# Item 1's second norm copied ahead of exponentials; TensorE reordered around the fourth score group; fourth tap product in the wait for the residual

## The edit

On VectorE the fourth tap product (t = 3) goes ahead of item 0's residual, behind a wait for GpSimd's adds of item 0; the second half of the similarity weights is copied before item 0's second norm is applied; item 1's linear attention runs before tile 0's lists, not between their halves; in `largest_sums(1)` item 1's second norm is applied before the strikes instead of after them. On ScalarE item 1's second norm is copied before `exp_unchosen(0)` and `exp_chosen(1)`, and `exp_all(0)` moves behind the last tanh group. On TensorE the window products of tile 3 are spread differently, the images of batch 9 go ahead of `scores(0)`, and the residual product, the second half of the similarity weights and the bias of item 1 go between `scores(2)` and `scores(3)`. The building of `later` on GpSimd moves behind the norms. Some `stay_busy` calls change.

```diff
--- before.py
+++ after.py
@@ -377,9 +377,6 @@
             ln_pow(HALVES[1])
             for b in range(0, WIN):
                 window_adds(b)
-            link(nc.gpsimd.memset(later[:], 1.0))
-            nc.gpsimd.affine_select(out=later[:], in_=later[:], compare_op=ALU.is_gt, fill=0.0, base=-(NT - P),
-                                    pattern=[[1, 2 * NT - P]], channel_multiplier=-1).then_inc(s["later_ready"], 1)
             ln_pow(HALVES[0])
             for b in range(WIN, NBAT):
                 window_adds(b)
@@ -430,6 +427,9 @@
                 return nc.gpsimd.tensor_tensor(out[:, t % 2], src[:, t % 2],
                                                crec[:, t % 2].unsqueeze(2).to_broadcast([P, PH_HEADS, NC_]), ALU.mult)
 
+            link(nc.gpsimd.memset(later[:], 1.0))
+            nc.gpsimd.affine_select(out=later[:], in_=later[:], compare_op=ALU.is_gt, fill=0.0, base=-(NT - P),
+                                    pattern=[[1, 2 * NT - P]], channel_multiplier=-1).then_inc(s["later_ready"], 1)
             pair_sums(0)
             pair_sums(1)
             chosen_less_largest(0)
@@ -731,10 +731,11 @@
             weighted_images(4)
             dve.wait_ge(s["far_ready"], 1)
             far_v = dve.value_load(far[0:1, 0:1], min_val=0, max_val=1)
+            dve.wait_ge(s["wsum_ready"], WIN * TPB)
+            tap_product(3)
             with dve.If(far_v > 0):
                 far_all_shifts(0, 4)
             residual(0)
-            tap_product(3)
             ticket = linear_attended(0)
             weighted_images(5, lambda: norm_apply(ticket, t_b[:], HALVES[0]))
             weighted_images(6)
@@ -757,14 +758,14 @@
                 far_all_shifts(1, 0)
             similarity_weights(0)
             residual(1)
+            similarity_weights(1)
             ticket = attended(0)
-            similarity_weights(1)
             norm_apply(ticket, t_a[:], HALVES[0])
             dve.wait_ge(s["ln_T"], norm_tiles(2, 0) + TPB)
             nc.vector.tensor_copy(xlT[:, 0:TOK], bank(T2_BANK[0])[:, 0:TOK]).then_inc(s["xlT0_ready"], 1)
-            item1 = {}
-
-            def lists(t, after_first=None, between=None):
+            ticket = linear_attended(1)
+
+            def lists(t, after_first=None):
 
                 topv = top[:, t % 2].rearrange("q p h k -> q (p h) k")
                 if t >= 2:
@@ -775,16 +776,14 @@
                 for r in range(2 * PH_HEADS):
                     if r % PH_HEADS == 0:
                         p = r // PH_HEADS + 1
-                        if between and p == 2:
-                            between()
+                        if after_first and p == 2:
+                            after_first()
                         if t == 0:
                             dve.wait_ge(s["sim_psum"], p)
                         else:
                             dve.wait_ge(s["sim_ready"], 2 * (t - 1) + p)
                     last = nc.vector.max(topv[:, r, 0:8], src[r])
                 link(last)
-                if after_first:
-                    after_first()
                 for r in range(2 * PH_HEADS):
                     last = nc.vector.match_replace(simr[:, r, :], topv[:, r, 0:8], src[r], NEG)
                 last.then_inc(s["sim_used"], 1)
@@ -802,11 +801,11 @@
                 for h in range(PH_HEADS):
                     last = nc.vector.max(top2[:, t % 2, h, 0:8], c[:, h, :])
                 link(last)
+                if between:
+                    between()
                 for h in range(PH_HEADS):
                     last = nc.vector.match_replace(candr[:, h, :], top2[:, t % 2, h, 0:8], c[:, h, :], NEG)
                 link(last)
-                if between:
-                    between()
                 for h in range(PH_HEADS):
                     last = nc.vector.max(top2[:, t % 2, h, 8:16], candr[:, h, :])
                 last.then_inc(s["top2_ready"], 1)
@@ -837,8 +836,7 @@
                 nc.vector.tensor_tensor(hw[:, tokcols(t)], bank(PWT_BANKS[t % 2])[0:NC_, tokcols(t)], hgel[:, tokcols(t)],
                                         ALU.mult).then_inc(s["hw_ready"], 1)
 
-            lists(0, lambda: norm_apply(item1["linear"], t_b[:], HALVES[1]),
-                  lambda: item1.update(linear=linear_attended(1)))
+            lists(0, lambda: norm_apply(ticket, t_b[:], HALVES[1]))
             lists(1)
             largest_sums(0)
             strike(0)
@@ -1172,17 +1170,17 @@
             tanhs(4)
             tanhs(5)
             tanhs(6)
+            tanhs(7)
             exp_all(0)
-            tanhs(7)
             scores_exp(1)
             act.wait_ge(s["gc_psum"], 1)
             nc.scalar.activation(gcomb[:], bank(6)[:, 0:C], ACT.Copy)
             nc.scalar.activation(cbrow[:], bank(6)[0:1, C:2 * C], ACT.Copy).then_inc(s["value_weights_ready"], 1)
             exp_all(1)
             exp_chosen(0)
+            normed_copied(2, 1)
             exp_unchosen(0)
             exp_chosen(1)
-            normed_copied(2, 1)
             sim_copy(2)
             sim_copy(3)
             exp_unchosen(1)
@@ -1372,14 +1370,18 @@
                 pe.wait_ge(s["dcn_ready"], n + 1)
                 mm(bank(QN_BANK[n])[:, 0:TOK], wt("mid", "out_w"), dcnT[:, batchcols(n)]).then_inc(s["x2_psum"], 1)
 
+            def projection_bias(n):
+                mm(kv_psum(n)[:, :, 0:D1 + C], ones_row[:], twice(row("bkv")), True, False)
+
+            def query_projection(n):
+                mm(bank(QN_BANK[n])[0:D1, 0:TOK], wt("mid", "wq"), x2[:, batchcols(n)]).then_inc(s["q_psum"], 1)
+
             def projections(n):
                 kv = kv_psum(n)[:, :, 0:D1 + C]
-                mm(kv, ones_row[:], twice(row("bkv")), True, False)
                 pe.wait_ge(s["x2_ready"], n + 1)
                 for a, t in enumerate(HALVES[n]):
                     last = mm(kv[:, a], x2[:, tokcols(t)], wt("mid", "wkv"), False, a == TPB - 1)
                 last.then_inc(s["kv_psum"], 1)
-                mm(bank(QN_BANK[n])[0:D1, 0:TOK], wt("mid", "wq"), x2[:, batchcols(n)]).then_inc(s["q_psum"], 1)
 
             def tokens(n):
                 for a, t in enumerate(HALVES[n]):
@@ -1472,19 +1474,22 @@
                 far_images(0, 4)
             pe.wait_ge(s["mid_in"], 16)
             pe.wait_ge(s["winw_ready"], 3)
+            window_sums(3, range(0, 1))
             residual_product(0)
+            projection_bias(0)
             projections(0)
-            window_sums(3, range(0, 4))
+            query_projection(0)
+            window_sums(3, range(1, 3))
             key_sums(0)
             tokens(0)
-            window_sums(3, range(4, 6))
+            window_sums(3, range(3, 5))
             numerators(0)
-            window_sums(3, range(6, K2))
+            window_sums(3, range(5, K2))
             pe.wait_ge(s["peer_in"], 16)
             pe.wait_ge(s["keys_ready"], 2)
             similarity_weights(0)
             pe.wait_ge(s["winw_ready"], TILES)
-            stay_busy(6, 7)
+            stay_busy(4, 7)
             pe.wait_ge(s["x2T_ready"], 1)
             transposed(1, 0, bank(T1_BANK[0]))
             queries_and_keys(0)
@@ -1492,8 +1497,8 @@
             accumulate(5)
             images_again(8)
             accumulate(6)
+            images_again(9)
             scores(0)
-            images_again(9)
             accumulate(7)
             accumulate(8)
             scores(1)
@@ -1501,15 +1506,16 @@
             with pe.If(far_v > 0):
                 far_images(1, 0)
             scores(2)
+            residual_product(1)
+            similarity_weights(1)
+            projection_bias(1)
             scores(3)
-            residual_product(1)
+            projections(1)
             values(0)
-            projections(1)
+            query_projection(1)
+            key_sums(1)
             tokens(1)
-            pe.wait_ge(s["prep_ready"], 1)
-            similarity_weights(1)
-            key_sums(1)
-            stay_busy(4, 6)
+            numerators(1)
             transposed(2, 0, bank(T2_BANK[0]))
 
             def similarities(t):
@@ -1523,8 +1529,6 @@
                     pe.wait_ge(s["sim_ready"], 2)
                 for p in range(2):
                     mm(bank(SIM_BANKS[t][p]), xlT[:, tokcols(t)], wsim[:, p, :]).then_inc(s["sim_psum"], 1)
-                    if t == 0 and p == 0:
-                        numerators(1)
 
             similarities(0)
             similarities(1)
@@ -1537,6 +1541,7 @@
                     stay_busy(5, 5)
             stay_busy(3, 5)
             values(1)
+            stay_busy(6, 5)
             pe.wait_ge(s["ln_eps"], NORMS.index((2, 1)) + 1)
             stay_busy(3, 5)
             transposed(2, 1, bank(T2_BANK[1]))
```

## The computation

```python
x = x + deformable_conv(group_norm(x))       # bilinear taps weighted by a softmax mask
x = linear_attention(x)                      # softplus(Q), softplus(K), residual
t = tokens(x)
n1 = layer_norm(t)
h = tanh(q[:, :, None, :] + k[:, None, :, :] + bt)
e = exp(einsum('bijq,qo->bij', h, Wa) + ba[0])
t = t + (e / (e.sum(-1, keepdims=True) + EPS)) @ n1
n2 = layer_norm(t)                           # "second norm"
sim = einsum('pbnhd,hkpd->pbnhk', (n2 @ W_q).reshape(...), keys)
sx, ix = top_k(sim[0], 16); sy, iy = top_k(sim[1], 16)
scores, idx = top_k(sx[..., :, None] + sy[..., None, :], 16)   # per head, 8 heads
t = t + softmax(scores) weighted experts(n2, idx)
t = t + non_local_attention(layer_norm(t))
t = t + mixture_of_experts(layer_norm(t))
```

## Baseline

| what | value |
|---|---|
| median of 3 runs | 200.72 us |
| the profiled execution: its own time | 199.24 us |
| its span in the trace | 197.5 us |
| mean granted TensorE clock | 0.914 |
| busy: TensorE / VectorE / ScalarE / GpSimd | 155.3 / 139.8 / 82.5 / 58.0 us |
| VectorE busy, 91 to 105 us | 13.83 of 14.00 us |
| VectorE busy, 116 to 122 us | 2.86 of 6.00 us |
| VectorE busy, 122 to 145 us | 22.59 of 23.00 us |
| TensorE busy, 145 to 197.5 us, at granted clock 1.00 | 44.48 of 52.50 us |

### One profiled run, no edit

The page is one execution under the profiler, slowest core; times in us unless marked ns, Lnnn a source line. Parts: engine busy times, 40 slices in busy tenths (PEclk is TensorE's granted clock), DMA queues, the critical chain, the costliest instruction groups (busy, mean ns, idle before and its releaser), DMA issues.

```text
span 197.5 us, 2918 instructions
## 1 busy us (share of the span) xinstructions
PE 155.3 (79%) x885; PEld 95.6 (48%) x892; DVE 139.8 (71%) x708; ACT 82.5 (42%) x180; POOL 58.0 (29%) x100
## 2 busy tenths in 40 slices
PE   7889789898989959892895459702677799999893
PEld 2368569897758735551233123601244476444340
DVE  1663797991189774399997948999997468663571
ACT  4473558100648864727994026411100340633200
POOL 8692100475018500110532171525651102000000
PEclk9997999999999999998599558965599999999999
DMA  6930000000000000000000000000000000008911
GB/s 181 431 160 0 3 0 0 2 3 0 2 0 5 2 0 3 0 0 2 0 5 0 0 0 2 0 0 2 0 3 0 0 0 2 0 12 193 210 22 53
DMA packets 2403, 6.40 MB, mean 32 GB/s; under 512 B 193, under 2 KB 961, under 8 KB 2130
## 3 DMA queue, kind: packets, MB, share of 16 engines
q1 hardware_dynamic: 2240, 6.03, 10.1%
q10 hardware_dynamic: 146, 0.17, 0.6%
HBM read 5.91 MB, written 0.29 MB: 31 GB/s over the span
## 4 chain that ended last, share of the span: by engine, by line
PE 42%; DVE 32%; ACT 13%; POOL 5%; issue 4%; DMA 2%; POOLq 0%; DVEq 0%; ACTq 0%
PE ps L1241 37%; ACT arena L1115 6%; DVE simr L789 3%; DVE arena L644 3%; PE ps L1340 3%; DVE candr L806 2%; POOL gn_sh L345 2%; DVE conv_sb L793 2%; DMA x_sb<-x 2%; DVE conv_sb L784 2%; PE ps L1251 1%; DVE arena L811 1%; DVE arena L803 1%; DVE xl L484 1%; DVE arena L820 1%
## 5 line engine op out<-in xcount | busy, mean ns | idle before, releaser
L1241 PE MATMUL ps<-idle_work 128*128 128x512 bf16 (+2 forms) x89 | 28.3, 447 | 10.2 <-DVE arena L820 5.1
L1241 PE MATMUL ps<-arena,w_first 128*32 128x256 f32 (+1 forms) x200 | 20.0, 379 | 7.2 <-ACT arena L1115 4.8
L368 POOL TENSOR_TENSOR rstd<-veps,neg_half 128x2 f32<-128x2 f32 x10 | 7.4, 735 | 52.8 <-DVE veps L478 49.2
L1115 ACT ACTIVATE arena<-qrep,kcol 128x256 f32<-128x256 f32 x52 | 21.1, 494 | 0.2
L1241 PEld LDWEIGHTS ps<-idle_work 128*128 128x128 bf16 x96 | 9.8, 112 | 22.8 <-issue 7.9
L374 POOL TENSOR_TENSOR wprod<-wprod 128x256 f32<-128x256 f32 x20 | 14.2, 731 | 19.3 <-DVE wprod L662 19.3
L1241 PEld LDWEIGHTS ps<-arena,w_first 128*32 128x32 f32 (+1 forms) x200 | 13.3, 144 | 12.2 <-ACT arena L1115 5.9
L662 DVE TENSOR_TENSOR wprod<-ps,win_w 128x640 f32<-128x640 f32 x20 | 15.6, 817 | 1.6 <-PE ps L1340 1.3
L1241 PE MATMUL ps<-xlT,w_moe 128*128 128x512 f32 x36 | 16.1, 597 | 0.0
L1241 PE MATMUL ps<-w_first,wprod 128*128 128x128 f32 x100 | 12.7, 276 | 0.0
L398 POOL TENSOR_TENSOR arena<-conv_sb 128x64 f32<-128x64 f32 (+5 forms) x28 | 7.2, 297 | 18.0 <-DVE conv_sb L793 18.0
(11 more groups left out here) (246 smaller groups left out, 315.3 us busy)
## 6 DMA issues: line engine op xcount, KB each, us to landing
arena<-gate_dram SPq DMA_DIRECT2D x4, 512.0 KB, 7.9
w_moe<-pack_moe SPq DMA_DIRECT2D x1, 1728.0 KB, 10.3
w_peer<-pack_peer SPq DMA_DIRECT2D x1, 1057.5 KB, 6.6
w_conv<-pack_conv SPq DMA_DIRECT2D x1, 280.0 KB, 3.9
x_sb<-x SPq DMA_DIRECT2D x1, 256.0 KB, 3.6
out<-x1T SPq DMA_DIRECT2D x1, 256.0 KB, 2.1
w_mid<-pack_mid SPq DMA_DIRECT2D x1, 232.0 KB, 3.9
w_first<-pack_first ACTq DMA_DIRECT2D x1, 167.0 KB, 3.1
```

The costliest lines, as they stand in the source:

```text
L368: nc.gpsimd.tensor_tensor(rstd[:, tiles], veps[:, tiles], neg_half[:, tiles], ALU.pow).then_inc(s["ln_rstd"], 1)
L1115: last = nc.scalar.activation(htan[:, b % 2, j, :], qrep[:, batchcols(n)], ACT.Tanh, bias=kcol[:, g:g + 1])
L1241: return nc.tensor.matmul(out, lhsT, rhs, start=start, stop=stop)
```

## On the chip

Faster: a run takes 3.6% less time than it did.

The changed kernel takes 192.70 us, the median of 5 runs (192.01 to 195.07), against 200.11 us before (199.18 to 204.42). The ratio is 0.9639, with a 95% interval of 0.9586 to 0.9693: faster by 3.6%. A ratio rests only on those executions of a kernel that lie within 1.5% of its fastest, while the medians and the brackets hold all of them. The profiled execution took 194.77 us, with a span of 193.0 us and a mean granted clock of 0.920; it is one of the longer ones of the five.

The account below looks back on a forecast made before the run. The prediction took the kernel to be bound by a chain hopping between engines, and from about 88 us by VectorE's lists. 3.4 + 3.1 = 6.5 us, less 0.7 for new waits: 200.7 - 5.8 = 194.9 us, range 191.8 to 198.2.

Parts of the forecast that it names:

- The main cause, the copy of item 1's second norm: ScalarE's copy ahead of the exponentials, norm before the strikes: nearly all of VectorE's 3.1 us idle before tile 2's lists goes.
- The images of batch 9: On TensorE, ahead of the first score group: VectorE's last weighted images and sums start about 0.9 us sooner.
- new waits: 0.7 us taken off the gain, since similarity weights and bias now stand ahead of the fourth score group.
- The tap product and the window products: Upstream, the tap product in the wait with the respread window products gives some 0.5 us.
- ScalarE's tanh groups then end about 3.5 us earlier: On ScalarE, following from item 1's first norm being written some 3.5 us sooner.
- VectorE's wait of 0.88 us for the attended values goes: On VectorE, this wait disappears, adding 0.9 us to the 2.5 us from the lists, 3.4 us together.
- The norm that the tanh groups need: Item 1's first norm, at 88.23 us before: written some 3.5 us sooner, with linear attention ahead of the lists.
- VectorE's lists: VectorE's lists of tiles 0 and 1 end about 2.5 us earlier.
- the part ahead of the attended values: Upstream gain of 3.4 us: 2.5 from VectorE's earlier lists plus 0.9 from its wait for the attended values.
- The lists of tiles 2 and 3: Behind the earlier gains, these lists are VectorE's alone and should keep their length.
- The clock in the last stage, the way to a slower kernel: TensorE's clock at half for some 10 us adds about 8.5 us, 203.4 us; slower by over 2%: chance 0.03.

## Review

### Why the prediction was right in its sum and off in its parts

The forecast was 194.9 us in a range of 191.8 to 198.2, and the kernel took 192.70 us, 7.4 us less than before, where 5.8 was forecast.

**The main cause, the copy of item 1's second norm: right.** The forecast said that ScalarE's copy waited behind two exponentials and that taking it ahead of them, with the norm applied before the strikes, would end VectorE's waits of 2.58 and 0.53 us. (The strikes are the `match_replace` calls, which take the eight largest values found out of a list.) With the change VectorE goes from item 1's attended values to the first strike of tile 2 in 10.84 us (106.26 to 117.10), where it took 14.02 (107.52 to 121.54): 3.18 us against 3.1 forecast. With the copy alone put back behind the exponentials, the kernel took 195.84 us against 192.70 (by the ratios to the kernel before, 0.9759 and 0.9639, it is 2.4 us), and both waits returned in full; with the copy alone moved in the old kernel, 2.57 us came back in the trace, and the ratio to before was 0.9883. This is the largest single part of the gain. The forecast left the clock of the similarity matmuls out. In the old kernel the granted clock was at half from 110 us on, ahead of the norm, and the eight matmuls took 5.60 us:

```profile
115.94 5.60 PE L1241 MATMUL ps<-wsim,xlT 128*128 128x512 f32 x8 [2.78 <-ACT xlT L1095]
```

In the new kernel they took 3.70 us at full clock; with the copy put back the clock fell while TensorE stood idle for 4.49 us, and they took 5.80 us. With the copy alone moved in the old kernel the clock was still at half and they took 5.28 us, and yet only 0.59 of the 3.11 us of waits were left. So the copy's place is the main cause: moving it paid even at half clock. From that kernel to the new one the two stages lost another 0.67 us; the earlier norm, the clock and the added idle matmuls can all have a part in it, and no run separates them. The Trainium skill, "TensorE: Matmul & The Clock Gate", table at the head of the page, calls ScalarE's queue strictly first in, first out. By that rule the copy can't pass an exponential that waits, and the trace agrees: with the copy put back it started at 114.10 us, right after the two exponentials, of which the first had been held up 7.67 us, though the norm was written from 109.05 on.

**The images of batch 9: right in size, but not all of it arrived.** Forecast was a start of the sums 0.9 us earlier. Counted from item 0's linear attention, they came 1.17 us earlier (12.76 us before, 11.59 after). At item 0's attended values only 0.41 us of that was left (22.24 and 21.83 us): the residual product, the weights and the bias now ahead of the fourth score group took the rest. That is 0.76 us, where the forecast had taken off 0.7 for new waits, and with the old order around the fourth score group these attended values did come 0.75 us earlier. But this delay did not reach the end: by item 0's second transposes the same new order was 1.26 us ahead of the old one. With the images put back the stage up to item 1's attended values was 0.99 us longer, of which 0.2 us was a longer stretch at half clock.

**The tap product and the window products: a little more than forecast,** 0.75 us against 0.5.

**The step that failed: "ScalarE's tanh groups then end about 3.5 us earlier", and that VectorE's wait of 0.88 us for the attended values goes.** The trace of the new kernel was 1.32 us late ahead of all that was changed, so the times in this part are counted from the end of item 0's last adds on TensorE (47.19 us before, 48.51 after). TensorE's lines, of the kernel before and then of the kernel after, with item 1's transposes last in each:

```profile
88.75 0.47 PE L1251 MATMUL ps<-w_first,xl 128*128 128x128 f32 x2
```

```profile
81.79 5.20 PE L1239 MATMUL ps<-wsim,xlT 128*128 128x512 f32 x8 [0.52 <-DVE xlT L765]
...
87.95 0.44 PE L1249 MATMUL ps<-w_first,xl 128*128 128x128 f32 x2
```

The norm that the tanh groups need was written 4.6 us earlier, more than the 3.5 forecast. TensorE took its transposes only 2.1 us earlier, and the tanh groups ended 2.6 us earlier, not 3.5; 0.4 of these 2.6 us is the exponential `exp_all(0)` (0.52 us), which had stood ahead of the last tanh group and now stands behind it. VectorE's lists ran 3.4 us ahead, not 2.5, so its wait for the attended values did not go but grew from 0.88 to 1.71 us.

Two things held the transposes back, and the forecast had a term for neither. The larger is the clock. TensorE's granted clock fell to half at 82 us, where it had been full before the change, and eight similarity matmuls ahead of the transposes took 5.20 us. With idle matmuls in the gaps ahead of them they took 3.70 us at full clock; the transposes then came 3.6 us earlier than in the old kernel, the tanh groups ended 4.1 us earlier, the wait was 0.35 us, and the part ahead of the attended values gave 4.1 us, more than the 3.4 forecast. The smaller is TensorE's order: the similarity matmuls and the value weights stand ahead of the transposes in its program, so that even at full clock the norm's lead of 4.9 us became 3.6 us. The forecast looked for a half clock in the last stage alone. In the trace of the new kernel the part ahead of the attended values gave 0.75 + 1.83 = 2.6 us and not 3.4.

**The lists of tiles 2 and 3 kept their length: right.** From the first maximum of tile 2 to the end it was 78.75 us before, the second wait of 0.53 us included, and 78.06 after.

**The clock in the last stage, the way to a slower kernel: did not come.** From 143 to 190 us the granted clock was 1.00 (0.99 before).

**The sum.** Counted from the same instant on TensorE the traces give 2.6 + 3.2 = 5.8 us, the forecast's sum, and that agreement is luck. Upstream of the attended values the forecast had 3.4 us less 0.7 for new waits. The new order was worth 4.1 us, the half clock took 1.5 us of it, and the new waits did not reach the end. The two profiled executions are only 4.5 us apart (5.8 less the late start of 1.3), and the medians 7.4 us, because the profiled executions are not the median ones: that of the old kernel, 199.24 us, lies 0.9 us below its median, and that of the new one, 194.77 us, lies 2.1 us above. The latter is 2.8 us above its shortest, as much as the late start of 1.3 us and the 1.5 us of the half clock. That the shorter executions lacked these two losses is not shown, since none of them was traced.

### What to carry to other kernels

When a value comes from one engine and is needed by another, read how long it lies finished before the engine in between takes it up, and what that engine has ahead of it in its own program: here the norm lay finished for 2.9 us, and moving one line gave about 3 us. Follow a value that comes earlier through the program of every engine down to the one that is late, and through the clock at which TensorE will get to it: a norm written 4.6 us earlier brought its transposes forward by 2.1 us at half clock and by 3.6 us at full clock. Compare two orders at the same granted clock. Against a trace at half clock two pieces of this change looked worth nothing, and against one at full clock each was worth about 1.2 us.

### What the runs showed of the hardware

Two gaps of 0.86 and 0.52 us on TensorE, with 2.62 busy of 4.00 us, came before a fall of the granted clock to half, in three of the traces at nearly the same place: the eight matmuls took 5.20, 5.15 (the copy put back) and 5.40 us (the images put back). Those are the three traces that have item 1's linear attention ahead of the lists and the new order around the fourth score group, without filled gaps. With the gaps filled the clock stayed full, and it did so in the four traces with the old order in at least one of the two (the old kernel, that kernel with the copy alone moved, the linear attention put back, the fourth score group put back). Yet in the trace with the linear attention put back TensorE was busy only 2.00 of 4.00 us there and its clock stayed full over the same matmuls, so what the engine did just before does not alone decide it.

Six traces share all the code up to item 0's linear attention and reach it between 53.95 and 56.49 us, with a granted clock between 0.74 and 0.91 from 10 to 30 us. A difference of 1 us between two single traces means nothing until they are cut at a common instant. The Trainium skill, "TensorE: Matmul & The Clock Gate", section "What's actually happening", says that the number of matmuls that run cold varies between runs of one kernel; these traces agree in that the same code met granted clocks of 0.74 to 0.91. That the spread of 2.5 us comes from the clock is not shown: it does not order the six, since the lowest clock (0.74) went with 54.84 us.
